# Reordering TensorE's transposes, scores, mask fills and value products in two masked graph-attention layers

### What does this kernel compute?

```python
# layer 0
h = jnp.maximum(_layernorm(x, axis=-1), 0.0)
scores = jnp.einsum('hnd,hmd->hnm', q, k)            # q = h * SCALE per head, k = x2 per head
scores = jnp.where(adj > 0, scores, NEG_FILL)
out = jnp.einsum('hnm,hmd->hnd', softmax(scores), vv)
x = x + out
# layer 1
h = jnp.maximum(_layernorm(x, axis=-1), 0.0)
hw = jnp.einsum('nf,kfp->knp', h, W)
f1, f2 = einsum('knp,kp->kn', hw, a_src), einsum('knp,kp->kn', hw, a_dst)
e = leaky_relu(f2[:, :, None] + f1[:, None, :], negative_slope=0.2)
e = jnp.where(adj[None] > 0, e, NEG_INF)
out = jnp.einsum('knm,kmp->knp', softmax(e), hw)
x = x + out
```

### What does the change do?

Layer 0: each four blocks were two scores, four transposes, two scores, four value products; they become two transposes, two scores, two transposes, two scores, four value products. Layer 1: the fills of blocks 0 and 4, which stood ahead of the four transposes, now stand behind them, as the one of block 8 did. The work itself and all waits are the same.

```diff
             def body(u):
                 for b0 in range(0, BLK, 4):
-                    if layer == 0:
-                        scores(u, b0)
-                        scores(u, b0 + 1)
-                    elif b0 in FILLS and b0 < 8:
-                        fill(u, *FILLS[b0])
-                    for b in range(b0, b0 + 4):
+                    for b in range(b0, b0 + 4, 2):
                         turn(u, b)
-                    if layer == 0:
-                        scores(u, b0 + 2)
-                        scores(u, b0 + 3)
-                    elif b0 == 8:
+                        turn(u, b + 1)
+                        if layer == 0:
+                            scores(u, b)
+                            scores(u, b + 1)
+                    if b0 in FILLS and layer == 1:
                         fill(u, *FILLS[b0])
                     if b0 == 4:
                         turn_out(u)
```

### What did one profiled run look like?

One profiled execution on the slowest core, in us unless ns is written; L12 is line 12 of the kernel. 1 busy time (PEld: TensorE's weight loads), 2 busy tenths in 40 slices (PEclk: granted clock), 3 DMA queues, 4 the chain that ended last, 5 costly groups with the idle time before them and its releaser, 6 DMA issues. The chain is left out here.

```text
span 5724.3 us, 119999 instructions
## 1 busy us (share of the span) xinstructions
PE 5477.9 (96%) x40066; PEld 3913.7 (68%) x40066; DVE 3953.8 (69%) x7802; ACT 4464.9 (78%) x6598; POOL 58.3 (1%) x105
## 2 busy tenths in 40 slices
PE   3599999999999999999999779999999999999999
PEld 2377777777777777777777436666666666666666
DVE  4455555444444444444444579999999999999998
ACT  3477777777777777777777439999999999999998
POOL 2000000000000000000000000000000000000000
PEclk9999999999999999999999889999999999999999
DMA  9744443111122111231211241113111311132111
GB/s 281 252 150 157 160 163 124 63 61 61 62 94 72 61 62 61 73 93 64 73 63 46 92 148 64 62 63 131 66 66 66 131 67 66 66 127 71 66 66 37
DMA packets 284105, 536.85 MB, mean 94 GB/s; under 512 B 93920, under 2 KB 225504, under 8 KB 243984
## 3 DMA queue, kind: packets, MB, share of 16 engines
q1 hardware_dynamic: 276240, 493.04, 24.9%
q0 software_dynamic: 7680, 41.95, 2.1%
HBM read 442.17 MB, written 92.73 MB: 93 GB/s over the span
## 5 line engine op out<-in xcount | busy, mean ns | idle before, releaser
L869 DVE CUSTOM_DVE_ANT_0 b_z<-b_s_ps,b_mask 128x512 f32<-128x512 f32 x2048 | 1356.5, 688 | 1426.2 <-PE b_s_ps L723 1333.6
L973 ACT ACTIVATE b_pt<-b_t_ps 128x1024 f32<-128x1024 f32 x1024 | 1044.6, 1020 | 689.8 <-PE b_t_ps L706 689.8
L723 PE MATMUL b_s_ps<-b_k,b_q 128*128 128x512 f32 x4096 | 1221.3, 419 | 58.6 <-DMA b_k<-k_parts 23.5
L952 ACT ACTIVATE b_z<-b_z,b_nm 128x1024 f32<-128x1024 f32 x1024 | 1170.7, 1143 | 46.2 <-DVE b_nm L882 46.2
L952 ACT ACTIVATE d_z<-d_z,d_nm 128x1024 f32<-128x1024 f32 x1024 | 1183.6, 1156 | 27.1 <-DVE d_nm L882 27.1
L973 ACT ACTIVATE d_pt<-d_t_ps 128x1024 f32<-128x1024 f32 x1024 | 1050.6, 1026 | 42.7 <-PE d_t_ps L706 42.7
L706 PE MATMUL d_t_ps<-ident,d_z 128*128 128x128 f32 x8192 | 1016.4, 277 | 0.4 <-ACT d_pt L973 0.4
L706 PEld LDWEIGHTS d_t_ps<-ident,d_z 128*128 128x128 f32 x8192 | 885.2, 141 | 167.4 <-ACT d_z L952 78.2
L739 PE MATMUL d_o_ps<-d_pt,d_v 128*64 128x256 f32 x8192 | 998.2, 386 | 0.0
L739 PE MATMUL b_o_ps<-b_pt,b_v 128*64 128x256 f32 x8192 | 997.2, 385 | 0.0
L706 PE MATMUL b_t_ps<-ident,b_z 128*128 128x128 f32 x8192 | 981.4, 273 | 0.0
(11 more groups left out here) (87 smaller groups left out, 1913.7 us busy)
## 6 DMA issues: line engine op xcount, KB each, us to landing
d_mask<-masks SPq DMA_DIRECT2D x128, 1024.0 KB, 6.7
b_mask<-masks SPq DMA_DIRECT2D x96, 1024.0 KB, 6.1
b_adj<-in_adj SPq DMA_DIRECT2D x32, 2048.0 KB, 12.3
b_q<-q_parts SPq DMA_DIRECT2D x512, 64.0 KB, 2.2
masks<-b_mask POOLq DMA_DIRECT2D x32, 1024.0 KB, 4.3
q_parts<-a_q_st SPq DMA_DIRECT2D x32, 512.0 KB, 5.6
b_k<-k_parts SPq DMA_DIRECT2D x8, 2048.0 KB, 8.4
d_f_bc<-f SPq DMA_DIRECT2D x8, 2048.0 KB, 7.2
```

Of the source, the lines that this page charges most:

```text
L723: mm = pe.matmul(s_ps[:, k % 2, :], q_sb[:, v4, e, :], k_sb[:, h2, k * AW:(k + 1) * AW], start=(e == 0), stop=(e == 1))
L869: nc.vector.tensor_tensor_reduce(out=z[:, v8 % 4, k * AW:(k + 1) * AW], in0=s_ps[:, k % 2, :], in1=mask[:, mslot, k * AW:(k + 1) * AW], sc ...
L952: nc.scalar.activation(zc, zc, ACT.Exp, bias=nm[:, v8:v8 + 1], accum_out=rs[:, v8, e:e + 1]).then_inc(s["exp"], 1)
L973: nc.scalar.activation(pt[:, b % PT - 1:b % PT + 1, :], t_ps[:, b % 4 - 1:b % 4 + 1, :], ACT.Copy).then_inc(s["evac"], 1)
```

### What were the times without the change?

| | |
|---|---|
| median of 3 runs | 5726.21 us (5725.86 to 5732.73) |
| the profiled execution | 5726.08 us, span 5724.3 us |
| stretch 300 to 2900 us (layer 0) | TensorE 2587.17 us busy of 2600, VectorE 1324.97, ScalarE 1916.39 |
| stretch 3350 to 5650 us (layer 1) | TensorE 2261.84 us busy of 2300, VectorE 2199.61, ScalarE 2100.26 |
| granted TensorE clock in these stretches | 1.00 and 0.99 |
| layer 0, start to start of TensorE's groups | scores to transposes 1.03 us, transposes (4 blocks) to scores 1.66, scores to values 1.10, values to scores 1.87; four blocks 5.66 |
| layer 1, start to start of TensorE's groups | fill to transposes 0.86 us, transposes to values 1.90, transposes to fill 1.81, fill to values 0.84, values to transposes or fill 1.88; one unit 18.04 |

### What was predicted before the run?

The prediction took TensorE to bound both layers and added about +30 us for layer 0 and about +30 us for layer 1 to 5726 us, giving 5786 us, range 5685 to 5865.

### Faster or slower?

The kernel now needs 3.4% more time.

The changed kernel takes 5923.73 us (median, 5919.48 to 5927.36) against 5728.41 us for the kernel before on the same chips. The ratio is 1.034, 95% interval 1.0322 to 1.0358: 195 us slower, far above the predicted 5786 us and above the range.

The account below looks back on a forecast made before the run.

Parts of the forecast that it names:

- TensorE bounds both layers: Both layers: TensorE busy 2587 of 2600 us in layer 0, 2262 of 2300 in layer 1; change-overs and waits count.
- Layer 0: some 20 us gained on change-overs, 50 us lost where the second pair of scores waits for VectorE: Layer 0, 512 rounds: 5.63 us against 5.66 for four blocks, but 0.1 us wait a round; about +30 us.
- Layer 1: the cheaper change-overs give 28 us: Layer 1: transposes, fill, values 4.53 us against 4.64, twice a unit; 28 us less over 128 units if nothing waits.
- Layer 1: the late fill lengthens a loop: Layer 1, block 4's fill to next unit's transposes: 6.34 + 2.44 + 0.1 + 9.39, about 18.3 us against 18.04; about +30 us.
- The other side, 5678 us if nothing waits: Both layers: VectorE in time, ScalarE's chain shorter, only cheaper change-overs left, 5726 - 20 - 28; chance 0.22 for faster by over 0.2%.

### Why was the prediction right in direction and wrong in layer 1?

**The main cause.** In a unit of layer 1 TensorE transposes 16 blocks of softmax weights, four at a time, and multiplies them with the values (the value products); ScalarE copies the transposed blocks out two by two. Three short fills, at blocks 0, 4 and 8, write the mask that VectorE adds to its scores; VectorE's maximum of a tile of scores then releases ScalarE's exponentials. Moving the fill of block 4 behind its transposes costs the time: with it alone moved the kernel took 5950.11 us, with the fill of block 0 alone moved 5715.76 us, against 5726.94 us before. In the unchanged kernel the fill of block 4 (0.86 us of TensorE's time) stood between the value products and the transposes of blocks 4 to 7, and just in those 0.86 us ScalarE finished a copy: value products, copy of the outputs, an exponential, copy of blocks 2 and 3. The transposes of blocks 6 and 7 overwrite the buffers of blocks 2 and 3. Without the fill in front they are due 0.9 us earlier, the copy is not, and TensorE stops: 1.82 us between the two halves instead of 0.87. With layer 1's new order alone the kernel took 5894.16 us, 167 us over the kernel before; with ScalarE's copy of the outputs also moved behind that copy it took 5779.91 us, so 114 us hung on this wait. With VectorE's maximum instead taken ahead of the addition that waits for the fill it took 5849.24 us, so 45 us hung on the second wait, at block 10. With both, 5732.59 us, against 5729.10 for the kernel before on the same chip: no difference clear of noise. The two edits alone, 114 and 45 us, add up to within 3 us of what they take back together (162 us).

**TensorE bounds both layers, so what counts is the change-overs and whether the new places make TensorE wait.** Right. Its busy time says little here: 2590 of 2600 us in layer 0 after the change, 2587 before, though fewer units went through; the rate of value products showed it.

**Layer 0: some 20 us gained on change-overs, 50 us lost where the second pair of scores waits for VectorE, about +30 us.** Right in kind and size, though 0.03 us in each of 512 rounds is 15 us and not 20. The difference between the full change and layer 1's order alone is 29.6 us (5923.73 - 5894.16, on different chips). In the trace the second pair starts 1.80 us after the first (1.84 predicted) and the last score's weight load waits 0.22 or 0.28 us. A unit takes 23.26 us from start to start (1501.01 to 1524.27) against 23.05: 0.21 x 128 = 27 us. Units differ among themselves (23.05 and 23.21 us for two in a row before), but the value products, 0.9% fewer in 2000 us, say the same. The wait itself was not taken away by a run, so this split is read from the trace alone.

**Layer 1: the cheaper change-overs give 28 us.** Half of it. The fill of block 0 alone behind its transposes gave 5715.76 us, ratio 0.9979 (0.9970 to 0.9989), 0.11 us a unit. At block 4 nothing is gained, by the trace of the changed kernel: the small product that turns the outputs follows there, and it takes 0.59 us up to the values where it took 0.49, and 0.84 us from the fill to it. The Trainium skill, TensorEngine Tiling (Array Packing), section Key Properties, says that changing the tiling mode drains TensorE; the value products are the 64-column ones here. The trace agrees in part: the weight path stands idle for 0.36 to 0.39 us between value products and scores and 0.38 or 0.39 us between value products and the transposes behind them, and not at all between transposes and scores. But from layer 1's transposes to the value products it is 0.17 us, and from the small product to them nothing, so a full drain at each change is not shown.

**Layer 1: the late fill lengthens a loop through the maximum and the exponentials up to the one that the next unit's first transposes need, to 18.3 us, about +30 us.** This is the step that failed; layer 1 lost 167 us. The late fill does hold up the maximum and the exponential behind it: ScalarE waits 1.41 us there. But the prediction let only one thing hang on that exponential, the next unit's first transposes nine microseconds on. Two nearer dependencies of TensorE on ScalarE were left out: the copies of transposed blocks, of which there are four buffers. The one at block 10 stands right behind the held-up exponential (0.50 us a unit), the one at block 6 stands behind the copy of the outputs (0.95 us a unit). The sum should have been 17.93 + 0.95 + 0.50 = 19.38 us; 19.35 was measured. The predicted dependency cost nothing: in the changed kernel the next unit's first transposes start 1.88 us behind the value products, as before, and 1.87 us with only the copy of the outputs moved. In that run the late fill was left with the wait at block 10 alone, and the unit took 18.43 us. Only where the maximum was taken ahead, which cuts the predicted loop, did the first transposes wait, 0.15 us with both edits, for an exponential of the unit's second tile whose own maximum came late.

That layer 1 came out slower, as forecast, was in good part luck: 114 of its 167 us hung on the copy of blocks 2 and 3, a wait that the prediction did not have, and that went away with the fills left as late as they were.

**The other side, 5678 us if nothing waits.** It did not come: both layers waited, and the best order of layer 1 that was run, with the fill of block 0 alone moved, gave 11 us and not 28.

The Trainium skill, Perfetto Trace Analysis, section Optimization Strategy under Identifying Performance Opportunities, takes one gap that keeps returning on the engine that should be saturated as a possible sign of too few buffers. The trace of the changed kernel shows such a gap (201 stops for `d_pt`, ScalarE's copies of transposed blocks, in 1950 us), but the runs show that here the order on ScalarE and VectorE was enough: the same four buffers served without such a stop when one copy and one maximum moved (106 stops were left with the copy alone). No run tried more buffers.

### What carries over to other kernels?

When a short instruction group moves from ahead of a long one to behind it, everything in the long group is due earlier by that time. For each of its instructions, ask what other engine has to hand back a buffer, and follow that engine's own order back to what it waits for. A margin of zero hardly shows in the profile before: here it stood as 0.08 us in one group, and moving 0.86 us of work away made 0.95 us a unit of it. A move can also bring up a wait elsewhere: moving one fill cost 223 us, moving both 167.

### What did the runs show that was not expected?

Moving more cost less: with the fill of block 4 alone behind its transposes the kernel took 5950.11 us, with both fills 5894.16 us. With block 4's fill alone moved, VectorE's lateness caught the fill of block 0 in its old place, ahead of its transposes (0.49 us idle ahead of it).

What a wait for a copy cost in layer 1 is read from the idle time ahead of the weight loads, not from that ahead of the matmuls: 0.95 and 0.51 us idle weight path went with 0.95 and 0.50 us lost, where the matmul rows show 0.72 and 0.27. In layer 0 even that overstates the loss: 0.22 us of idle weight path, within a group of scores, cost 0.06 us, and 0.28 us cost 0.12.
